# The last four experts in token halves, and the second half's queries inside the attention's loop

## The edit

In the last four experts all four units of the first half run before the four of the second. The first half's sums are then copied out, transposed and added to X between the second half's units, and its moments, norm (now on ScalarE, with an offset from GpSimd) and scales are made beside the second half's last products. The last unit's combine weight moves from GpSimd to VectorE. Behind the last products only the second half is updated, and the first half rounded and turned into queries. The second half's scales, rounding, transposes, query products and transposes back are done in steps 0 to 7 of the attention's loop, in the banks of the probabilities (4 and 5), after ScalarE has copied these out; its queries are scaled and biased on ScalarE instead of VectorE.

The diff, cut to its core (semaphores and helpers of the last layer were renamed or shared with the new code):

```diff
@@ -37,6 +37,9 @@
 QUAD = 4
+UNITS = [(q, g) for q in range(QUAD) for g in range(2)]
+LAST_UNITS = [(q, g) for g in range(2) for q in range(QUAD)]
+LAST_QUAD = E // QUAD - 1
 ALIGN = 128
@@ -52,6 +55,7 @@
 V2_BANKS = (6, 7, 0, 1)
+LATE_Q = ((2, 1), (3, 5))
 FIRST_HALF = range(PAIRS // 2)
@@ -630,9 +634,20 @@
                     pool.wait_ge(moments_ready, B * n + PAIRS * (h + 1))
-                    nc.gpsimd.tensor_scalar(VE[:, half], MV[:, half, 1], LN_EPS, None, ALU.add).then_inc(vareps_ready, 1)
-                    pool.wait_ge(vareps_ready, 2 * n + h + 1)
+                    vareps.up(nc.gpsimd.tensor_scalar(VE[:, half], MV[:, half, 1], LN_EPS, None, ALU.add))
+                    pool.wait_ge(vareps.sem, vareps.n)
                     nc.gpsimd.tensor_tensor(RS[:, half], VE[:, half], NEGHALF[:, half], ALU.pow).then_inc(rstd_ready, 1)
+            def rstd_and_offset(n, h):
+                half = slice(h * PAIRS, (h + 1) * PAIRS)
+                pool.wait_ge(moments_ready, B * n + PAIRS * (h + 1))
+                vareps.up(nc.gpsimd.tensor_scalar(VE[:, half], MV[:, half, 1], LN_EPS, None, ALU.add))
+                vareps.up(nc.gpsimd.tensor_scalar(NMR[:, half], MV[:, half, 0], -1.0, None, ALU.mult))
+                pool.wait_ge(vareps.sem, vareps.n)
+                nc.gpsimd.tensor_tensor(RS[:, half], VE[:, half], NEGHALF[:, half], ALU.pow).then_inc(rstd_ready, 1)
+                pool.wait_ge(rstd_ready, 2 * n + h + 1)
+                nc.gpsimd.tensor_tensor(NMR[:, half], NMR[:, half], RS[:, half], ALU.mult).then_inc(ln_offset, 1)
             rstd(0)
@@ -650,10 +665,10 @@
                 nc.gpsimd.tensor_scalar(RAWD3[:, i, :], RAWD3[:, i, :], SWI[:, j:j + 1], MAGIC, ALU.mult, ALU.add).then_inc(wround_ready, 1)
-            def head_keys(a, keys):
+            def head_keys(a, keys, units=range(2 * B)):
                 pool.wait_ge(ident_ready, 9)
-                for s in range(2 * B):
+                for s in units:
                     b, k = s // 2, s % 2
@@ -699,27 +714,36 @@
             shared_lo(3)
-            def pool_quad(i, last):
...
-            pool.wait_ge(x_new, 4 * B)
+            def weighted(i, n, q, g):
+                pool.wait_ge(up_done, i * 8 + 4 + n + 1)
+                if g == 0:
+                    pool.wait_ge(ce_loaded[q], i * 16 + 16)
+                nc.gpsimd.tensor_tensor(HE[:, n % 2], HE[:, n % 2], CE[:, q, g * NB:(g + 1) * NB], ALU.mult).then_inc(ce_done, 1)
+            def next_weights_lo(i, q):
+                pool.wait_ge(w_hi, i * QUAD + q + 5)
+                nc.gpsimd.tensor_tensor(WL[:, q], RAWE[:, q], WH[:, q].bitcast(F32), ALU.subtract).then_inc(w_lo, 1)
+            with pool.Fori(0, LAST_QUAD) as i:
+                for n, (q, g) in enumerate(UNITS):
+                    weighted(i, n, q, g)
+                    if g == 1:
+                        next_weights_lo(i, q)
+            for n, (q, g) in enumerate(LAST_UNITS[:-1]):
+                if n < 2:
+                    next_weights_lo(LAST_QUAD, n)
+                weighted(LAST_QUAD, n, q, g)
+            pool.wait_ge(ln_ready, B * 4)
+            rstd_and_offset(4, 0)
+            pool.wait_ge(down_done, 2 * (E + 2))
+            pool.wait_ge(w2_tern, 3 * B)
             pool.wait_ge(rows_gated, 3)
-            head_keys(1, K2T)
+            head_keys(1, K2T, range(2))
+            rstd_and_offset(4, 1)
+            head_keys(1, K2T, range(2, 2 * B))
             pool.wait_ge(ln_ready, B * 5)
@@ -981,26 +998,53 @@
             nc.scalar.activation(COMBT[:], ps[0:E, 2:4, :].rearrange("p b n -> p (b n)"), ACT.Copy).then_inc(combT_ready, 1)
-            def act_quad(i, last):
...
-                            weights_hi(q, i * 16 + 32, i * 8 + 2 * q + 2)
+            def next_weights_hi(i, q):
+                weights_hi(q, i * 16 + 32, i * 8 + 2 * q + 2)
+            with act.Fori(0, LAST_QUAD) as i:
+                for n, (q, g) in enumerate(UNITS):
+                    t = i * 8 + 4 + n
+                    expert_silu(t, n % 2)
+                    if n:
+                        expert_hi(t - 1, 1 - n % 2, ce_done, t - 4)
+                    if g == 0:
+                        next_weights_hi(i, q)
                 expert_hi(i * 8 + 11, 1, ce_done, i * 8 + 8)
-            with act.Fori(0, E // QUAD - 1) as i:
...
-                act.wait_ge(down_done, 2 * (E + 1) + g + 1)
+            def moe_out(g, count):
+                act.wait_ge(down_done, count)
                 for c in range(KC):
                     nc.scalar.activation(LT[:, c, g * NB:(g + 1) * NB], ps[:, 4 + 2 * c + g, :], ACT.Copy).then_inc(moe_evac, 1)
+            def normalize(n, b, i):
+                act.wait_ge(ln_offset, i)
+                nc.scalar.activation(LN[:, b, :], X[:, b, :], ACT.Identity, bias=NMR[:, b:b + 1], scale=RS[:, b:b + 1]).then_inc(ln_ready, 1)
+            def round_ln(h, i):
+                act.wait_ge(ln_scales, i)
+                for b in range(h * PAIRS, (h + 1) * PAIRS):
+                    nc.scalar.activation(LN[:, b, :], LN[:, b, :], ACT.Copy, bias=MAGIC, scale=INV[:, b:b + 1]).then_inc(rounded, 1)
+            next_weights_hi(LAST_QUAD, 0)
+            for n, (q, g) in enumerate(LAST_UNITS):
+                t = LAST_QUAD * 8 + 4 + n
+                expert_silu(t, n % 2)
+                if n:
+                    expert_hi(t - 1, 1 - n % 2, ce_done, t - 4)
+                if n == 1:
+                    next_weights_hi(LAST_QUAD, 1)
+                if n == 5:
+                    moe_out(0, LAST_QUAD * 8 + 8)
+            for b in range(2):
+                normalize(4, b, 1)
+            expert_hi(LAST_QUAD * 8 + 11, 1, ce_done, LAST_QUAD * 8 + 8)
+            for b in range(2, PAIRS):
+                normalize(4, b, 1)
+            moe_out(1, 2 * (E + 2))
             def integers(psum_sem, count, done, pairs=range(PAIRS), bank=0):
@@ -1010,12 +1054,36 @@
                                          ps[:, bank + j % 2, :].rearrange("p (b k t) -> p k b t", b=2, k=KC), ACT.Copy, bias=-MAGIC).then_inc(done, 1)
-            for b in range(B):
-                if b % PAIRS == 0:
-                    integers(lnT_psum, PAIRS * 4, lnT_done, (FIRST_HALF, SECOND_HALF)[b // PAIRS])
+            def query_rows(b, src):
                 act.wait_ge(q_psum, b + 1)
-                nc.scalar.activation(Q2[:, b, :], ps[:, 2 + b % 2, 0:C], ACT.Copy, scale=DEQ[:, b:b + 1]).then_inc(q_scaled, 1)
-            attention_exp(1, lambda s: None)
+                nc.scalar.activation(Q2[:, b, :], src, ACT.Copy, scale=DEQ[:, b:b + 1]).then_inc(q_scaled, 1)
+            round_ln(0, 1)
+            integers(lnT_psum, PAIRS * 4, lnT_done, FIRST_HALF, 4)
+            for b in range(PAIRS):
+                query_rows(b, ps[:, 2 + b % 2, 0:C])
+            for b in range(PAIRS, B):
+                normalize(4, b, 2)
+            def late_queries(s):
+                if s == 0:
+                    round_ln(1, 2)
+                for j, s0 in LATE_Q:
+                    if s == s0:
+                        integers(lnT_psum, PAIRS * 4, lnT_done, (j,), 4 - j % 2)
+                    elif s == s0 + 1:
+                        for i in range(2):
+                            query_rows(2 * j + i, ps[:, 4 + i, 0:C])
+                    elif s == s0 + 2:
+                        act.wait_ge(qT_psum, j + 1)
+                        for k in range(KC):
+                            nc.scalar.activation(LT[:, k, 2 * j * P:(2 * j + 2) * P].rearrange("p (b t) -> p b t", b=2),
+                                                 ps[:, 4, :].rearrange("p (b k t) -> p k b t", b=2, k=KC)[:, k], ACT.Identity,
+                                                 bias=BQ2[:, k:k + 1], scale=SW[:, k:k + 1]).then_inc(qT_ready, 1)
+            attention_exp(1, late_queries)
             integers(oT_psum, 0, oT_ready)
@@ -1333,7 +1390,7 @@
                     if a == 1 and s == 0:
-                        queries_l2(SECOND_HALF)
+                        scales_ln(4, 1)
                     if s >= 2:
@@ -1472,29 +1529,64 @@
                 nc.vector.scalar_tensor_tensor(WT2[:, m, bass.ds(i * C, C)], w, NHT[:, m:m + 1], ABOVE[:], ALU.is_lt, ALU.subtract).then_inc(w2_tern, 1)
-            def dve_quad(i, tern):
...
-                            tern(q)
+            def dve_quad(i, slot):
+                for n in range(8):
+                    t = i * 8 + 4 + n
+                    expert_up(t, n % 2)
+                    if n:
+                        expert_lo(t - 1, 1 - n % 2)
+                    if n in (1, 3, 5):
+                        ternary(i, n // 2, slot)
                 expert_lo(i * 8 + 11, 1)
-            with dve.Fori(0, E // QUAD // 2) as i2:
+            with dve.Fori(0, LAST_QUAD // 2) as i2:
                 for half in range(2):
-                    i = i2 * 2 + half
-                    dve_quad(i, lambda m: ternary(i, m, half))
-            for b in range(B):
+                    dve_quad(i2 * 2 + half, half)
```

(174 more changed lines are left out.)

3 lines of the change are left out of this document (removed).

## The computation

```python
# mixture of experts: 32 experts and a shared one, hidden size 128 and 256
def body(acc, ws):
    ew1, ew2, ew3, ce = ws
    h = jax.nn.silu(x @ ew1.T) * (x @ ew3.T)
    return (acc + ce[:, None] * (h @ ew2.T), None)
y, _ = jax.lax.scan(body, jnp.zeros_like(x), (w1, w2, w3, combine.T))
shared = jax.nn.silu(x @ sw1.T) * (x @ sw3.T) @ sw2.T
return (y + shared).reshape(B, S, H)
...
# attention on the context; _qdq rounds each row to 8 bits by its own maximum
q = _qdq(x) @ _qdq(wq).T + bq
...
attn = jax.nn.softmax(jnp.einsum('bnhd,bmhd->bhnm', q, k) * scale, axis=-1)
o = jnp.einsum('bhnm,bmhd->bnhd', attn, v).reshape(B, N, C)
out = _qdq(o) @ _qdq(wp).T + bp
...
x = x + jnp.tanh(g_ffn[1]) * _L1_ffn_ref(_layernorm(x, axis=-1), ...)
x = x + jnp.tanh(g_xattn[2]) * _L2_xattn_ref(_layernorm(x, axis=-1), ctx_2048, ...)
```

## Where the time went without the edit

| | |
|---|---|
| time, median of 3 runs | 713.9 us (711.7 to 714.4) |
| profiled execution, own time | 709.78 us |
| profiled execution, span | 707.9 us |
| TensorE busy | 603.9 us, 85% of the span |
| VectorE busy | 511.2 us, 72% |
| ScalarE busy | 333.3 us, 47% |
| GpSimd busy | 296.4 us, 42% |
| granted TensorE clock, whole span | 0.951 |

### Its profile

How to read it: one execution, slowest core, us unless ns; L and a number is a source line. 1 busy time by engine, 2 the same in 40 slices (tenths; PEclk the granted TensorE clock), 3 DMA queues, 4 the chain that set the end, 5 groups by cost and what they waited for, 6 DMA issues and landing times.

```text
span 707.9 us, 9896 instructions
## 1 busy us (share of the span) xinstructions
PE 603.9 (85%) x3300; PEld 438.5 (62%) x3313; DVE 511.2 (72%) x880; ACT 333.3 (47%) x524; POOL 296.4 (42%) x258
## 2 busy tenths in 40 slices
PE   5988987998588999999999999994798746599776
PEld 3556765554367888888888888873455422477453
DVE  6997768898694656666565756567789788964795
ACT  3754354777343343343333343331576528443683
POOL 4001323223233656666656666543133346510163
PEclk9998999999799999999999999997899979899996
DMA  8810004400205333334333243003000000000001
GB/s 285 302 62 30 1 1 147 179 1 1 91 0 179 126 126 105 126 126 145 124 116 126 104 146 132 33 1 89 1 1 1 1 2 0 1 1 0 1 15 46
DMA packets 26791, 52.62 MB, mean 74 GB/s; under 512 B 3218, under 2 KB 15588, under 8 KB 26372
## 3 DMA queue, kind: packets, MB, share of 16 engines
q1 hardware_dynamic: 26756, 52.17, 21.3%
HBM read 49.40 MB, written 2.76 MB: 74 GB/s over the span
## 4 chain that ended last, share of the span: by engine, by line
PE 59%; DVE 16%; ACT 7%; issue 4%; POOL 3%; ACTq 0%; DVEq 0%; POOLq 0%
PE ps L1951 25%; PE ps L1960 12%; PE ps L1855 3%; PE ps L1819 2%; PE ps L1876 2%; DVE EX L1333 2%; DVE MX L1330 2%; DVE LN L1168 2%; PE ps L1806 2%; ACT EX L932 1%; PE ps L1717 1%; PE ps L2067 1%; DVE T L1657 1%; PE ps L2057 1%; PE ps L2086 1%
## 5 line engine op out<-in xcount | busy, mean ns | idle before, releaser
L710 POOL TENSOR_TENSOR HE<-HE,CE 128x512 f32<-128x512 f32 x64 | 103.5, 1617 | 102.8 <-DVE HE L1444 96.3
L956 ACT ACTIVATE SGE<-ps 128x512 f32<-128x512 f32 x68 | 40.7, 598 | 154.7 <-PE ps L1951 154.7
L1444 DVE TENSOR_TENSOR HE<-SGE,ps 128x512 f32<-128x512 f32 x68 | 46.4, 682 | 84.7 <-ACT SGE L956 84.6
L1951 PE MATMUL ps<-LH,WH 128*128 128x512 f32 x272 | 84.5, 392 | 2.7 <-DVE HE L1444 2.7
L1951 PE MATMUL ps<-LL,WH 128*128 128x512 f32 x272 | 84.5, 392 | 0.0
L1951 PE MATMUL ps<-LH,WL 128*128 128x512 f32 x272 | 84.2, 391 | 0.0
L1450 DVE TENSOR_TENSOR HLE<-HE,HHE 128x512 fp32r<-128x512 f32 x64 | 50.9, 795 | 16.7 <-ACT HHE L963 16.7
L1951 PEld LDWEIGHTS ps<-LH,WH 128*128 128x128 f32 x272 | 51.1, 189 | 14.0 <-issue 3.4
L1951 PEld LDWEIGHTS ps<-LH,WL 128*128 128x128 f32 x272 | 51.5, 189 | 10.8
L1951 PEld LDWEIGHTS ps<-LL,WH 128*128 128x128 f32 x272 | 51.5, 189 | 10.7
L713 POOL TENSOR_TENSOR WL<-RAWE,WH 128x768 fp32r<-128x768 f32 x30 | 56.8, 1895 | 0.0
(11 more groups left out here) (317 smaller groups left out, 1299.0 us busy)
## 6 DMA issues: line engine op xcount, KB each, us to landing
CE<-comb SPq DMA_DIRECT2D x32, 512.0 KB, 3.9
RAWE<-in_moe SPq DMA_DIRECT2D x34, 384.0 KB, 4.3
W2F<-in_w SPq DMA_DIRECT2D x1, 3072.0 KB, 12.3
W2S<-in_w SPq DMA_DIRECT2D x8, 384.0 KB, 4.5
RAWGU<-in_wgu SPq DMA_DIRECT2D x1, 1408.0 KB, 6.4
X<-in_x SPq DMA_DIRECT2D x2, 512.0 KB, 4.0
CTXT<-in_ctxT SPq DMA_DIRECT2D x1, 1024.0 KB, 5.1
CTX<-in_ctx SPq DMA_DIRECT2D x1, 1024.0 KB, 8.3
```

The source lines that it names most:

```text
L710: nc.gpsimd.tensor_tensor(HE[:, g], HE[:, g], CE[:, slot, g * NB:(g + 1) * NB], ALU.mult).then_inc(ce_done, 1)
L956: nc.scalar.activation(SGE[:, q], ps[:, 2 * q, :], ACT.Silu).then_inc(silu_done, 1)
L1444: nc.vector.tensor_tensor(HE[:, q], SGE[:, q], ps[:, 2 * q + 1, :], ALU.mult).then_inc(up_done, 1)
L1951: last = nc.tensor.matmul(ps[:, 2 * q + m, :], w[:, slot, (2 * m + k) * P:(2 * m + k + 1) * P], x[:, k, g * NB:(g + 1) * NB], start=n == 0 ...
```

## A guess before measuring

TensorE was taken to set the pace in the last experts, with short dependent steps behind them. The front's gain of about 5 us less the loop's loss of about 4.5 left 0.5 us gained: 713.4 us, range 707 to 720.

## Measured

Slower: a run takes 0.86% more time than it did.

The kernel became slower: 718.02 us (median of 6 runs, 715.42 to 718.26) against 712.8 us beside it, a ratio of 1.0086 with a 95% interval of 1.0057 to 1.0114 (the two medians alone give 1.0073). The profiled executions stand further apart, 718.16 and 709.78 us. The page after begins with

The account below looks back on a forecast made before the run.

Parts of the forecast that it names:

- The plan, a shorter tail behind the last products: Behind the last products: 9.5 us instead of 20.2 to the first scores, near 497.5; front gains about 5 us.
- How late these products end: Last experts: TensorE stands about 3 us before the seventh down product, drain about 2 us longer; end about 5.5 later.
- The late steps: Attention loop: scores wait behind late transposes, 2.2 us follow the copy where 1.1 did; six steps at 1.1 are 6.6 us.
- The first steps of the loop: Step 0 of the attention's loop: 2 us gained, because the second half's queries no longer stand there.
- The strongest way to be wrong: Stand before the seventh down product and drain cost 4 us more than counted: 718 us; chance of slower 0.32.

## Review

### Why the prediction of no change was wrong

The change made the kernel 0.86% slower (1.0086, interval 1.0057 to 1.0114) where 713.4 us, no change, had been forecast. The main cause is three places where an engine that works in program order got the new, movable work ahead of the work that the others waited for: TensorE stood for VectorE's updates of the first half's rows ahead of the seventh of its last ten down products, ScalarE normalized the first half ahead of the last rounding, and TensorE did the second half's query work in the attention's loop (the late work) ahead of the next scores. With these three orders mended, and all else of the change kept, it took 706.95 us, a ratio of 0.9933 (0.9906 to 0.9960). In one profile each, mending the first or the second alone made the stretch up to the first scores (the front) 3.8 or 3.0 us shorter, and mending the third alone the loop 3.3 us. The forecast had seen all three, and sized them too small.

- **The plan, a shorter tail behind the last products: right.** The time from their end to the first scores had been put at 9.5 us instead of 20.2; it measured 8.9.
- **How late these products end: the step that failed first.** Forecast 5.5 us later, from 3 us of stand and 2 us of longer drain; measured 9.6 (19.87 us instead of 10.28 behind the last gate and up products but one). TensorE's stand, with the rows' transposes in it, was 3.6 us where 3 had been counted, but the six products behind it took 2.49 us instead of 1.36, at a granted clock of 0.53. The drain (from the last gate and up products to the end of the last down products) got 4.9 us longer (11.05 instead of 6.19), not 2. The last up product starts 3.1 us behind the last gate and up products (at 485.96) instead of 0.7, 2.5 us later: 1.2 us go to the seventh unit's low part, which the change puts ahead of it and which waits for ScalarE's rounding, and 1.3 us to the fourth row's update and statistics; the forecast had named the second of these alone. The last rounding has its operand at 487.35 and starts at 489.56, because two normalizations ahead of it wait for four dependent instructions of GpSimd (2.3 us). And the last products took 2.94 us instead of 1.66, at half the clock; the combine weight on VectorE gives 1 us back. So the front gained 1.7 us where 5 had been forecast.
- **The late steps: mechanism right, size too small.** Forecast 1.1 us for each of six steps of the loop, because the scores come behind late work that itself waits for the copy of the probabilities. Five measured 4.4 to 4.5 us instead of 3.15, 1.3 each. With the scores put ahead they still took 3.7 to 4.1: what is left agrees with ScalarE's added 0.6 to 1.0 us a step, which stands between its exponential and the next transposes, and which the forecast had left out; no run took this work away.
- **The first steps of the loop: a gain that did not come.** 2 us had been set down as gained, because the second half's queries no longer stand in step 0. In their place came that half's scales on VectorE (1.6 us) and its rounding on ScalarE (1.71 us), and the first copy of the probabilities starts about 7.0 us behind the first scores, as before (6.94 and 7.02). Then comes the first of the late steps, the one that is not among the five: its transposes (1.08 us) stand ahead of the scores, at a granted clock of 0.50. From the copy to the second transposes of probabilities it is 4.8 us instead of 2.9, so this late step cost 1.9 us where 1.1 had been counted. (The scores behind them took 2.01 us at that clock in both kernels.) From the first scores to those transposes it took 11.72 us instead of 9.87. Together this stretch is 2.8 us of the loop's error: 1.9 us were lost, and 0.9 us had been forecast as gained. The loop as a whole lost 8.5 us, 4.5 had been forecast.
- **The strongest way to be wrong had been named with its cause, and its time was met in part by luck.** It was that the stand and the drain cost 4 us more than counted, and the time is 718 us. They did cost 4.1 us more. But the loop was 4.0 us dearer than counted as well, which was no part of it. And 718 us is 4.1 us over the 713.9 us from which the forecast started; by the ratio the kernel lost 6.1 us, and the kernel before took 712.8 us this time.
- **Which half of the change is to blame: neither alone.** With the second half's queries put back ahead of the loop it took 717.79 us, with the order by halves undone 717.05, both at 1.0073. The first has a short loop (72.6 us) and its first scores at 35.1 us, the second a short front (26.7 us) and a loop of 81.3. That the second kernel's loop was 2.0 us longer than the change's own goes with slow stretches of the clock in its profile (1.8 us of it). Its other executions have no profile, but their times (716.86 to 718.08 us) and their clocks over the whole span (0.944 to 0.949) are close to the profiled one's; why the clock stays low longer there is open.

### What to carry to other kernels

Work that is moved beside a critical chain is not free because its engine is idle there: on an engine that works in program order it must stand behind what the chain needs next, and not ahead of it, above all where the moved work itself waits for a third engine. Size every such place by the time until its last input comes, not by its own duration: here two normalizations of 0.5 us held the rounding 2.2 us, and transposes that take 0.9 us without a wait held TensorE 3.6 us. And where a change brings no gain, count from an event that both kernels share, stage by stage; undoing one half of it may show nothing, as here.

### What the runs showed of the hardware

TensorE's granted clock fell in pauses that looked harmless. Windows of the change, the six down products behind the stand, the gate and up products behind these, and the last six down products:

```profile
477.20:480.00 2.80, 2.80 (x9) 2.25 (x8) 0.90 (x3) 0.00 (x0) 0.00 (x0) 0.53 0.02 6
480.00:482.80 2.80, 2.80 (x14) 2.30 (x13) 0.00 (x0) 0.00 (x0) 0.00 (x0) 1.00 0.00 0
490.90:493.90 3.00, 2.92 (x6) 1.82 (x6) 1.57 (x3) 0.25 (x1) 0.00 (x0) 0.50 0.00 0
```

The eighth field is the granted clock: about half, the lower of its two levels (1.2 instead of 2.4 GHz), behind an idle time of 2.1 us and one of 4.5 us. It is not the same in every execution: with the second half's queries put back, the same idle time of 2.1 us was followed by six products of 1.39 us in all, at full clock, and with the last rounding put first, 2.37 us of idle time by last products of 1.66 us, at full clock too. The Trainium skill, "TensorE: Matmul & The Clock Gate", Part 1, says that the slow level is the default and activity releases it; the trace agrees, 0.53 in the window behind the stand and 1.00 in the next. Without the stand, and with all else of the change, the down products took 1.39 us: in the profiles compared here, mending an order gave back its wait and 1.1 us of clock with it.
